# A transformer block on one core: last queries by halves, more repeated products, a new order of work

### What does this kernel compute?

```python
x = x + L0_xattn(_layernorm(x), ctx, ctx)       # 8 heads, softmax over the HEADS: _softmax(scores, axis=1)
x = x + L0_ffn(_layernorm(x), rhs)              # rows quantised to int8, product, scaled back
x = x + L1_xattn(_layernorm(x), ctx, ctx, mask) # 16 heads of 8, softmax over the keys, biases
x = x + L1_ffn(_layernorm(x))                   # router over 8 experts, the best 6 weighed, and a shared one
```

### Which lines change?

The last group's queries are written to the stack and read back in two halves of 256 columns, with a semaphore for each half; the low part of the first half is copied out before the second half's product. The lists of all engines are put in a new order. In the head, runs of repeated products stand in more places: 86 products instead of 46. In each body there are 3 instead of 1, and in the tail 32 instead of 23. Cut to its core:

```diff
 # SyncE
+            def queries_hi_half(g, h):
+                if g < NG - 1:
+                    return
+                sp.wait_ge(qh1_ready, nth(g, h))
+                wait(sp, qs1_dma, 64 * g)
+                cols = half_cols(h)
+                for part in range(2):
+                    sp.dma_start(q_part[part][:, cols], Qh1[:, cols].bitcast(F32)).then_inc(q_stacked[h], 16)
+
+            def queries_lo_half(g, h):
+                if g < NG - 1:
+                    return
+                sp.wait_ge(drained[f"A{h}"], upto(g, f"Q1{h}"))
+                cols = half_cols(h)
+                sp.dma_start(q_part[2][:, cols], Ql1[:, cols].bitcast(F32)).then_inc(q_stacked[h], 16)
...
             def queries_half(g, i):
                 if g < NG - 1:
                     return
-                sp.wait_ge(q_written, 48 * g + 48)
+                sp.wait_ge(q_stacked[i], 48)
...
+            def both(g):
+                m = g - 1
                 keys_lo(g)
+                keys_hi(g)
                 keys_in(g)
+                queries_hi_half(g, 0)
+                queries_lo_half(g, 0)
                 queries_half(g, 0)
+                if has_next(g):
+                    load_x(g + 1)
+                queries_hi_half(g, 1)
+                queries_lo_half(g, 1)
+                if has_next(g):
+                    load_ctx(g + 1)
                 queries_half(g, 1)
                 queries_lo(g)
...
+                queries_in(g)
                 store(m)
 # ScalarE, head; then the end of the body
                 a1_q(g)
+                identity_r()
                 a1_fill(g)
                 a1_diag(g)
-                identity_r()
...
+                a3_q1_low(g, 0)
                 a3_t2(g, 1)
                 warm_exp()
                 a3_q1(g, 1)
-                a3_q1_low(g, 0)
-                a3_q1_low(g, 1)
 # TensorE, head
...
                 a3_qT(g, 0)
-                spin(3)
+                spin(5)
                 a3_qmm(g, 0)
-                spin(7)
+                spin(11)
                 a3_qT(g, 1)
+                spin(2)
                 a3_qmm(g, 1)
-                spin(5)
+                spin(8)
                 a3_t2(g, 0)
+                spin(2)
                 a3_q1(g, 0)
+                spin(2)
                 b_scores(g, 0)
                 a3_t2(g, 1)
+                b_scores(g, 1)
                 a3_q1_split(g, 0)
-                b_scores(g, 1)
                 a3_q1(g, 1)
+                spin(2)
                 a3_q1_split(g, 1)
 # TensorE, tail
             def stage_c(m):
-                spin(1, "AV01", m)
+                spin(3, "AV01", m)
                 b_turn(m, 0)
                 b_scores(m, 2)
                 b_scores(m, 3)
-                spin(5, "AV01", m)
+                spin(7, "AV01", m)
                 b_turn(m, 1)
                 b_scores(m, 4)
-                b_scores(m, 5)
-                spin(2, "AV01", m)
                 c1_scores(m, 0)
                 c1_scores(m, 1)
+                b_scores(m, 5)
+                spin(1, "AV01", m)
+                c1_scores(m, 2)
+                c1_scores(m, 3)
                 b_turn(m, 2)
                 b_scores(m, 6)
-                c1_scores(m, 2)
                 b_scores(m, 7)
-                c1_scores(m, 3)
                 c1_av(m, 0)
...
-                spin(11, "T3", m)
+                spin(13, "T3", m)
                 c2_t(m)
-                spin(3, "lg", m)
+                spin(4, "lg", m)
                 c2_router(m)
-                spin(1, "lgT", m)
+                spin(2, "lgT", m)
                 c2_lgT(m)
```

More of the change, by code:

```diff
@@ L252, in build @@
         qs1_dma, qs1_late = sem("qs1_dma"), sem("qs1_late")
+        q_stacked = [sem(f"q_stacked{h}") for h in range(2)]
         rec1, av_even = sem("rec1"), sem("av_even")
@@ L332, in queries_lo @@
             def queries_lo(g):
+                if g == NG - 1:
+                    return
                 for h in range(2):
@@ L489, in both @@
                 rstd(0, g)
-                fills(g)
                 headsum(g, 0)
+                bias_residual(m)
                 headsum(g, 1)
                 headsum(g, 2)
-                bias_residual(m)
+                fills(g)
                 headsum(g, 3)
+                rstd(3, m)
                 rstd_half(1, g, 0)
-                rstd(3, m)
-                rstd_half(1, g, 1)
             def stage_c(m):
+                rstd_half(1, m, 1)
                 rstd_half(2, m, 0)
@@ L790, in both @@
                 a1_ln(g)
+                a3_q1_low(m, 1)
                 a1_t(g)
@@ L794, in both @@
                 a1_k(g)
+                a1_diag(g)
+                a1_fill(g)
                 a2_exp(g, 0)
+                a1_v(g)
                 c1_exp(m, 0)
                 c1_exp(m, 1)
-                a1_v(g)
+                a2_exp(g, 1)
                 c1_exp(m, 2)
-                a2_exp(g, 1)
                 c1_exp(m, 3)
@@ L807, in both @@
                 c1_exp(m, 7)
+                c1_out(m, 1)
+                a3_o0(g, 0)
+                c2_oT(m, 0)
                 a2_exp(g, 3)
[L809 to L812, removed]
                 c2_oT(m, 1)
                 c2_x3(m, 0)
+                a3_ctx(g)
+                c2_x3(m, 1)
                 a3_k1(g)
-                c2_x3(m, 1)
+                c2_ln(m)
+                a3_k1_low(g)
+                c2_t(m)
                 a3_x1(g, 0)
-                a3_k1_low(g)
-                c2_ln(m)
+                normalize_half(1, x1, g, 0)
+                c2_router(m)
                 a3_v1(g)
-                c2_t(m)
-                normalize_half(1, x1, g, 0)
+                c2_exp(m)
+                a3_qT(g, 0)
+                warm_silu()
                 a3_o0(g, 1)
-                c2_router(m)
-                a3_qT(g, 0)
+                c2_silu(m, 0)
+                c2_w(m)
+                c2_silu(m, 1)
                 a3_x1(g, 1)
-                c2_exp(m)
-                warm_silu()
-                c2_silu(m, 0)
                 normalize_half(1, x1, g, 1)
-                a3_km(g)
[L832 to L842, removed]
+                c2_silu(m, 2)
+                a3_qT(g, 1)
+                normalize_half(2, x2, g, 0)
+                c2_silu(m, 3)
+                a3_t2(g, 0)
+                a3_km(g)
                 a3_q1(g, 0)
+                c2_silu(m, 4)
                 normalize_half(2, x2, g, 1)
-                c2_silu(m, 4)
+                a3_q1_low(g, 0)
                 a3_t2(g, 1)
@@ L873, in stage_c @@
                 c2_silu(m, 1)
+                c2_w(m)
                 c2_silu(m, 2)
-                c2_w(m)
                 c2_silu(m, 3)
@@ L1182, in stage_a @@
                 a1_stats(g)
+                normalize(0, xin, g)
+                zero_stack()
                 setup_mask()
-                normalize(0, xin, g)
+                setup_rhs()
                 setup_columns()
-                zero_stack()
                 setup_keep()
-                setup_rhs()
-                a3_sums(g)
                 a2_max(g, 0)
@@ L1195, in stage_a @@
                 a2_norm(g, 1)
+                setup_scales()
+                a3_stats1(g, 0)
                 a2_norm(g, 2)
-                a3_stats1(g, 0)
                 a2_norm(g, 3)
@@ L1223, in both @@
                 b_max(m, 6)
+                a2_max(g, 0)
                 b_max(m, 7)
-                a2_max(g, 0)
+                a3_sums(m)
                 b_mx(m)
@@ L1235, in both @@
                 c2_stats(m, 0)
+                c2_stats(m, 1)
                 a3_stats1(g, 0)
-                c2_stats(m, 1)
                 normalize(3, x3, m)
                 a2_norm(g, 3)
+                c2_t(m)
                 normalize_half(1, x1, g, 0)
-                c2_t(m)
-                a3_sums(g)
                 a3_quant(g, 0)
+                c2_soft(m)
+                c2_topk(m)
+                a3_x2(g, 0)
+                c2_keep(m)
                 a3_stats1(g, 1)
-                c2_soft(m)
-                a3_x2(g, 0)
+                c2_hidden(m, 0)
+                a3_stats2(g, 0)
                 normalize_half(1, x1, g, 1)
-                c2_topk(m)
-                c2_hidden(m, 0)
-                c2_keep(m)
+                c2_w(m)
                 a3_quant(g, 1)
-                a3_stats2(g, 0)
                 c2_hidden(m, 1)
-                c2_w(m)
                 normalize_half(2, x2, g, 0)
+                c2_weigh(m, 1)
                 a3_x2(g, 1)
-                c2_weigh(m, 1)
+                c2_hidden(m, 2)
                 a3_stats2(g, 1)
-                c2_hidden(m, 2)
                 c2_weigh(m, 2)
+                c2_hidden(m, 3)
                 normalize_half(2, x2, g, 1)
-                c2_hidden(m, 3)
+                c2_weigh(m, 3)
                 if has_next(g):
@@ L1270, in both @@
                     normalize(0, xin, g + 1)
+                b_max(g, 0)
```

(157 more changed lines are left out.)

41 lines of the change are left out of this document (13 added, 28 removed).

### Where does the old version spend its time?

One profiled execution on the slowest core, in us unless ns is written; L12 is line 12 of the kernel. 1 busy time (PEld: TensorE's weight loads), 2 busy tenths in 40 slices (PEclk: granted clock), 3 DMA queues, 4 the chain that ended last, 5 costly groups with the idle time before them and its releaser, 6 DMA issues.

```text
span 283.9 us, 5489 instructions
## 1 busy us (share of the span) xinstructions
PE 246.7 (87%) x1998; PEld 165.0 (58%) x1998; DVE 201.0 (71%) x529; ACT 172.5 (61%) x323; POOL 81.2 (29%) x94
## 2 busy tenths in 40 slices
PE   8678766699998899989997999899979996898895
PEld 5444543335666667636674676366746773675584
DVE  3539878854775899985777999956669988424363
ACT  1667762553865798649647987578567750563430
POOL 7059811301656010305651013036620300001000
PEclk9999999656999999999999999999999999899999
DMA  4500316350000380440002612600026026000001
GB/s 137 230 0 2 120 64 123 113 111 0 2 3 0 115 190 2 152 110 0 2 3 111 167 29 111 149 2 2 3 112 113 0 86 173 2 3 0 2 0 37
DMA packets 14826, 18.36 MB, mean 65 GB/s; under 512 B 1104, under 2 KB 8528, under 8 KB 14800
## 3 DMA queue, kind: packets, MB, share of 16 engines
q1 hardware_dynamic: 14800, 18.01, 22.4%
HBM read 10.67 MB, written 7.34 MB: 63 GB/s over the span
## 4 chain that ended last, share of the span: by engine, by line
PE 42%; ACT 19%; issue 18%; DVE 16%; DMA 2%; POOL 0%; SPq 0%; POOLq 0%; ACTq 0%; DVEq 0%
PE psD L1574 4%; PE psA L1350 4%; PE psA L1394 4%; PE psA L1404 3%; PE psO L1670 2%; ACT Km L631 2%; PE psO L1416 2%; ACT E L570 2%; ACT Qm L554 2%; DMA ctx<-in_ctx 2%; DVE negM L937 2%; DVE hid L1119 2%; DVE sg L1109 2%; DVE lnst L892 2%; ACT VS L643 2%
## 5 line engine op out<-in xcount | busy, mean ns | idle before, releaser
L460 POOL TENSOR_TENSOR hs<-E 128x512 f32<-128x512 f32 x16 | 23.7, 1480 | 59.7 <-ACT E L570 59.7
L937 DVE TENSOR_REDUCE negM<-psA 128x128 fp32r<-128x1024 f32 x14 | 17.1, 1225 | 20.5 <-PE psA L1394 18.8
L440 POOL TENSOR_TENSOR lnrs<-lnve,nhalf 128x2 f32<-128x2 f32 x16 | 11.2, 701 | 63.6 <-DVE lnve L903 63.5
L570 ACT ACTIVATE E<-psA 128x1024 f32<-128x1024 f32 x14 | 14.4, 1026 | 22.7 <-PE psA L1404 20.8
L681 ACT ACTIVATE E<-psC 128x1024 f32<-128x1024 f32 x16 | 16.5, 1033 | 11.8 <-PE psC L1558 11.8
L1670 PE MATMUL psO<-pack,hid 128*128 128x128 f32 x160 | 21.2, 279 | 1.1 <-DVE hid L1107 0.7
L948 DVE TENSOR_TENSOR E<-E,hrec 128x1024 f32<-128x1024 f32 x16 | 21.6, 1349 | 0.6
L1670 PEld LDWEIGHTS psO<-pack,hid 128*128 128x128 f32 x160 | 19.6, 191 | 3.5 <-DVE hid L1107 2.0
L446 POOL TENSOR_TENSOR lnrs<-lnve,nhalf 128x4 f32<-128x4 f32 x8 | 8.2, 1020 | 40.9 <-DVE lnve L903 40.9
L1333 PE MATMUL psD<-onesr 128*128 128x512 f32 x54 | 18.7, 481 | 1.0 <-POOL onesr L420 1.0
L1017 DVE TENSOR_REDUCE negM<-psC 128x8 f32<-128x1024 f32 x14 | 17.0, 1218 | 2.5 <-PE psC L1520 2.3
(11 more groups left out here) (234 smaller groups left out, 635.8 us busy)
## 6 DMA issues: line engine op xcount, KB each, us to landing
KS<-k_stack SPq DMA_DIRECT2D x8, 384.0 KB, 6.3
QS<-q_stack SPq DMA_DIRECT2D x12, 192.0 KB
k_stack<-Kh SPq DMA_DIRECT2D x8, 256.0 KB, 2.2
q_stack<-Qh SPq DMA_DIRECT2D x8, 256.0 KB, 2.3
xin<-in_x SPq DMA_DIRECT2D x4, 256.0 KB, 2.9
ctx<-in_ctx SPq DMA_DIRECT2D x4, 256.0 KB, 3.4
k_stack<-Kl SPq DMA_DIRECT2D x4, 256.0 KB, 2.3
q_stack<-Ql SPq DMA_DIRECT2D x4, 256.0 KB, 2.3
```

Of the source, the lines that this page charges most:

```text
L460: p.tensor_tensor(hs[:, 0:4], e[:, 0:4], e[:, 4:8], ALU.add).then_inc(hs_step, 1)
L570: a.activation(E0[b % 2][:].rearrange("p h q -> p (h q)"), scores0(g, b)[:, :], ACT.Exp, scale=0.25).then_inc(exp0, 1)
L937: v.tensor_reduce(negM0[:], scores0(g, b)[:, :].rearrange("p (h q) -> p q h", h=H0), AX.X, ALU.max, negate=True).then_inc(m0_ready, 1)
```

### How fast was the old version?

| | |
|---|---|
| median of 3 runs | 286.52 us (285.29 to 286.7) |
| the profiled execution's own time | 285.69 us |
| its span | 283.9 us |
| mean granted TensorE clock | 0.963 |
| busy, TensorE (PE) | 246.7 us, 87% |
| busy, VectorE (DVE) | 201.0 us, 71% |
| busy, ScalarE (ACT) | 172.5 us, 61% |
| busy, GpSimd (POOL) | 81.2 us, 29% |
| groups of products of ones (L1333) | 54, busy 18.7 us, mean of one 481 ns |

### What was expected?

The prediction took TensorE's lower clock from 50 to 78 us and the tail's start, where ScalarE idles, as bounds. It summed 286.5 - 4 - 0.5 - 4 + 1 = 279 us, 8 times in 10 between 273.5 and 284.5 us.

### Faster or slower?

Change in run time: -4.4%.

The kernel took 274.26 us (median of 4 runs, 271.62 to 276.64) against 285.90 us before; the ratio is 0.9559, with a 95% interval of 0.951 to 0.9609. By the ratio that is 12.6 us off (the medians differ by 11.6), where the prediction had 7.5. The median counts one slow execution, 276.64 us at a mean granted clock of 0.975, which the ratio leaves out. The profiled execution took 274.32 us, its span is 272.4 us, and its mean granted clock 0.987. The granted clock differs from one execution of a kernel to the next: after the change two other executions had 0.987 (274.21 us) and 1.000 (271.62 us).

The account below looks back on a forecast made before the run.

Parts of the forecast that it names:

- The body in new order counts as nothing, within 2 us: Three bodies: clock already full, so the new order was counted as nothing, within 2 us either way.
- The products in the head keep the clock, worth 4 us, and cost 1 us: Head: 40 more repeated products regain 4 of 8.5 us of lost TensorE clock; overrun into the path costs 1 us.
- the identity's wait: Head: moving the identity's copy forward removes most of a 1.08 us wait of TensorE, counted as 0.5 us.
- The halves bring the first exponential forward by 4 us: Tail's start: first half written and read about 4.6 us sooner; VectorE's row maxima come next, so 4 us counted.
- the 9.37 us idle time of ScalarE: Tail's start: ScalarE idles 9.37 us until the first exponential at 242.09 us; whole queries written only from 231.77 us.
- The strongest way to the other side, 291 us: Whole kernel: clock falls anyway, added products delay the chain 5 us, body costs the tail's gain; slower by over 0.5%: 0.09.

### Why the prediction had the direction and too little of the size

The forecast was 279 us, within 273.5 to 284.5; by the ratio the changed kernel takes 273.3 us (0.9559 x 285.90).

**What made the kernel faster.** Three things, and the largest single one is the new order of the bodies (the part of the lists that is run three times): done alone in the kernel before, it took the time from 285.91 to 282.04 us, and with the old bodies put back the changed kernel lost 2.3% (ratio 0.979 instead of 0.9559). The second is the start of the tail: writing the last queries whole instead of by halves in the changed kernel cost 1.9% (0.9747), within the error of those 2.3%, while halves alone in the old kernel gave a ratio of 0.9998, so they pay only with the rest of the change. The third is the repeated products in the head: 0.7% when added to the old kernel, 1.2% lost when taken out of the new. The parts done alone sum to 2.2% and the whole is 4.4%. The profiles point to the tail for the difference: behind the old start of the tail TensorE's clock falls, and the tail took 48.2 to 49.4 us in the profiles of the parts done alone, against 43.2 us with all parts. That is argued from single profiles; the new orders of the head and of the tail were not tried alone.

**"The body in new order counts as nothing, within 2 us": wrong, and this is the step that failed.** The prediction argued that the body's clock was full, and stopped there. But a full clock does not fix the time of a body: in the second body TensorE was idle for 4.4 of 58.5 us, 2.3 us of it in three kinds of wait for ScalarE (two around the split of the keys, 0.8 us each, and 0.7 us for the quantised rows). The new order cut these to 0.2 us and put other waits in their place, so that the idle time fell by 0.6 us; the busy time fell by 0.8 us, and the period became 57.2 us. With the first body's share the bodies gave 3.7 us in the profile, of the 4.0 us by which the sum came out too small against it (11.5 against 7.5). Putting the old bodies back restored the same three waits and the same 116.26 us between the first and the third output. Even 3.7 us is low: the changed kernel's first body has 3.4 us at the lower clock in it, and where the clock was full throughout, the new order shortened the bodies by 4.4 to 5.6 us (three profiles with the old order against two with the new).

**"The products in the head keep the clock, worth 4 us, and cost 1 us": right in kind, a little small.** The stretch up to the first body's row maxima, the identity's wait with it, gave 4.7 us where the prediction had 4 + 0.5 - 1 = 3.5. With 46 products in the new order, TensorE was busy for 10.6 instead of 14.4 of the 15 us ahead of the first body, its clock from 50 to 64 us was 0.59 instead of 0.88, and these maxima came 3.4 us later. The clock was not held throughout: TensorE still worked at its lower level for two spells of about 3.4 us, one between 54 and 58 us and one between 64 and 68 us in the profile. One execution with a mean clock of 1.000 took 271.62 us.

**"The halves bring the first exponential forward by 4 us": the size was near, partly by luck.** The tail gained 3.2 us, 2.5 of them before its first exponential; behind it the old tail had a spell of 3.4 us at the lower clock that the new one had not. The prediction read the 9.37 us idle time of ScalarE as the lateness of the load first, and put VectorE's maxima second. In the old order it is the other way round: TensorE's first score products of the tail stood behind a product that waits for VectorE's maxima, and with halves alone they started at 241.71 us, against 241.30 us before, though the load had started 2.1 us earlier. In the new order they go ahead of the product for the sixth maximum, and there the load's time counts: the whole write costs a wait of 2.11 us, with a lower clock behind it. That this term came out 0.8 us too large and the head's 1.2 us too small nearly cancels, which is luck too.

**"The strongest way to the other side, 291 us".** It needed a clock that falls all the same, products in the path and a body that costs what the tail gains. The clock fell for two short spells only, the first body's row maxima came 4.7 us earlier, TensorE's added products filled idle time (its idle time in the 15 us ahead of the first body fell from 5.4 to 0.6 us), and the bodies gained.

The Trainium skill, page "TensorE: Matmul & The Clock Gate", section "HAM oscillation — how this bites in real kernels", describes a matmul kernel whose clock goes down again and again because TensorE waits for transfers. The trace agrees in kind, with one fall: after the wait of 2.11 us for the whole queries, TensorE's granted clock was 0.65 over the next 14.8 us, though it was busy for 14.0 of them.

What stays open: which of the body's many swaps removes which wait was not tried one by one, and the 0.8 us by which TensorE's busy time fell in the second body, more than its idle time did, is not explained. What the new orders of the head and of the tail are worth by themselves was not measured. How the gain splits between the halves' wait and the clock behind it was not measured apart.

### What carries over to other kernels?

Do not count a new order of the busiest engine's list as nothing because its clock is full and its busy share above 90%: here it took a period from 58.5 to 57.2 us, and 4.3 us from the kernel by itself. List that engine's own waits per period, and then compare its idle and busy time as a whole, since a wait that goes can be replaced by others (2.1 us of waits removed, 0.6 us of idle time saved). Before crediting a transfer with an idle engine, look at what stands ahead of the waiting instruction in the list of the engine that feeds it: an earlier load is worth nothing until the order lets it be used. And where a lower clock follows a pause, judge changes together, since what one part wins ahead of a pause left in place can be lost behind it.

### What was not expected of the hardware?

A pause can cost more than its own length: with the last queries written whole, TensorE's wait of 2.11 us for them was followed by about 10 us at the lower clock, and the tail took 48.81 instead of 43.21 us. In the three kernels in which only the head's products, only the halves or only the new bodies were put into the old kernel, and which kept the old start of the tail, TensorE's clock was at the lower level for 10 us of it or more (0.57, 0.52 and 0.53 of full clock over stretches of 10 to 12 us), while in the profile before, with the same waits as with the halves alone, it was so for 3.4 us only. The same program's time moves with this: two executions of the changed kernel with mean clocks of 0.987 and 1.000 had spans of 272.4 and 269.7 us, so 0.013 x 272.4 = 3.5 us of lost clock went with 2.7 us of time.

Halving a write saves little of its time. With the queries written whole, the low part's write was issued at 222.91 us and the reads that wait for it at 225.07 us, 2.2 us later; for half of it, in the changed kernel, the two were 222.19 and 223.90 us, 1.7 us. The Trainium skill, page "DMA: Bandwidth & Descriptors", section "Anatomy of one DMA — SWDGE (gpsimd) path", gives a fixed part of about 2.0 us for transfers issued by GpSimd; these here are issued by SyncE, and no run shows that path. From issue to landing the profile after gives 2.0 us for a whole low part (256 KB, median of three) and 2.1 us for half of one (128 KB, median of two), so the size hardly counts here. What the halves gain is the earlier start, not a shorter transfer.
